# The mixture's fourth product moved behind the first slot's turn of probabilities, and its copy behind theirs

### What does this kernel compute?

```python
x = _layernorm(x + attn(x))            # linear attention, w1, quantised gelu, w2
q, k, v = x @ WQ, ctx @ WK, ctx @ WV   # 16 heads of width 8
scores = where(mask | future, -1e9, q k^T / sqrt(8))
x = _layernorm(x + (softmax(scores) v) @ WO)
shared = x @ W_shared.T
gate = softmax(x @ W_gate); w = top2(gate) / sum(top2(gate))
moe_out = w-weighted sum of (x @ W_expert.T)   # every expert has the same matrix
x = _layernorm(x + shared + moe_out + bias)
```

### Which lines change?

In slot 0 of a step, the tensor engine now turns the probabilities (8 transposes) before it waits for the mixture's bank and multiplies the fourth tile of group s - 2. The scalar engine likewise copies the turned probabilities out before it copies out that product. The number of instructions and their operands stay the same.

```diff
@@ scalar engine @@
             def phase3(s, p, slots=range(TG)):
                 nxt, prev, q = s + 1, s - 1, 1 - p
                 for t in slots:
+                    if exists(s):
+                        copy_pT(s * TG + t, t % 2)
                     if t == 0 and exists(s - 2):
                         collect((s - 2) * TG + TG - 1, TG - 1, p)
-                    if exists(s):
-                        copy_pT(s * TG + t, t % 2)
                     if t == 0 and exists(nxt):
                         copy_y(nxt)
@@ tensor engine @@
                         scores_close(s * TG + t + 1)
-                    if t == 0 and exists(s - 2):
-                        pe.wait_ge(moe_ready, (s - 2) * TG + 1)
-                        moe(s - 2, TG - 1)
                     if s == 0 and t == 0:
                         scores_close(1)
                     if exists(s):
                         turn_probabilities(s * TG + t, t)
+                    if t == 0 and exists(s - 2):
+                        pe.wait_ge(moe_ready, (s - 2) * TG + 1)
+                        moe(s - 2, TG - 1)
                     if t == 0 and exists(g):
                         after(pe, moe_ready, (s - 1) * TG - 1)
                         after(pe, v2_ready, g)
                         turn_y(g)
```

### What does the profiler show before the change?

How to read it: one execution, slowest core, us unless ns; L and a number is a source line. 1 busy time by engine, 2 the same in 40 slices (tenths; PEclk the granted TensorE clock), 3 DMA queues, 4 the chain that set the end, 5 groups by cost and what they waited for, 6 DMA issues and landing times.

```text
span 571.3 us, 23478 instructions
## 1 busy us (share of the span) xinstructions
PE 514.6 (90%) x9568; PEld 371.0 (65%) x9568; DVE 425.5 (74%) x1468; ACT 358.6 (63%) x643; POOL 347.7 (61%) x666
## 2 busy tenths in 40 slices
PE   2899999989999999988999999999999999999740
PEld 1677777767777777665666666666666666666530
DVE  2777777656777666565778898889888898889743
ACT  1565656657777778748657765677657666677320
POOL 6666666644577766631556666765776657765463
PEclk9999999999999999999999999999999999999775
DMA  6630000000000000011001011110111011100001
GB/s 165 178 100 2 3 2 3 2 3 1 1 2 1 2 1 2 1 40 27 26 3 48 5 49 50 49 27 26 49 50 47 7 49 49 50 22 3 23 18 37
DMA packets 24731, 17.47 MB, mean 31 GB/s; under 512 B 2096, under 2 KB 22448, under 8 KB 24624
## 3 DMA queue, kind: packets, MB, share of 16 engines
q1 hardware_dynamic: 24192, 15.90, 9.8%
q10 hardware_dynamic: 432, 0.07, 0.1%
HBM read 11.77 MB, written 4.19 MB: 28 GB/s over the span
## 4 chain that ended last, share of the span: by engine, by line
PE 74%; ACT 9%; DVE 7%; issue 7%; POOL 3%; DMA 1%; DVEq 0%; POOLq 0%; ACTq 0%
PE pair L1196 10%; PE pair L1160 9%; PE pair L1056 8%; PE pair L1242 7%; PE pair L1210 6%; PE pair L1051 6%; PE pair L1279 4%; PE pair L1270 3%; PE pair L1128 3%; ACT v L706 3%; PE pair L1298 3%; PE pair L1290 2%; PE pair L1228 2%; PE pair L1325 2%; ACT gel L718 2%
## 5 line engine op out<-in xcount | busy, mean ns | idle before, releaser
L725 ACT ACTIVATE gel<-pair 128x1024 f32<-128x1024 f32 x64 | 51.9, 810 | 63.0 <-PE pair L1242 63.0
L718 ACT ACTIVATE gel<-gel,row_scale 128x512 f32<-128x512 f32 x96 | 66.1, 720 | 33.1 <-DVE gel L943 20.7
L1210 PE MATMUL pair<-k_exp,qT 32*32 32x128 f32 (+1 forms) x2048 | 68.5, 327 | 0.2 <-PE pair L1210 0.2
L1196 PEld LDWEIGHTS pair<-w,gel 128*128 128x128 f32 x512 | 60.4, 192 | 8.0 <-issue 5.7
L1196 PE MATMUL pair<-w,gel 128*128 128x128 f32 x512 | 62.5, 276 | 1.0 <-ACT gel L651 1.0
L930 DVE TENSOR_REDUCE neg_max<-pair 128x16 f32<-128x1024 f32 x64 | 60.8, 950 | 1.6 <-PE pair L1210 1.3
L1160 PE MATMUL pair<-hT,w 128*128 128x512 f32 x128 | 58.2, 595 | 1.3 <-ACT lev L646 1.3
L1242 PE MATMUL pair<-ident,gel 128*128 128x128 f32 x384 | 56.1, 282 | 2.4 <-ACT gel L718 2.4
L526 POOL COPY v<-v 32x256 f32<-32x256 f32 x64 | 26.6, 416 | 51.3 <-ACT v L706 48.3
L1242 PEld LDWEIGHTS pair<-ident,gel 128*128 128x128 f32 x384 | 42.2, 141 | 21.1 <-issue 15.3
L514 POOL TENSOR_SCALAR k_exp<-k_sb,quad_mask 128x512 f32<-128x512 f32 x64 | 43.0, 687 | 6.0 <-issue 3.6
(11 more groups left out here) (127 smaller groups left out, 1231.4 us busy)
## 6 DMA issues: line engine op xcount, KB each, us to landing
X<-in_x SPq DMA_DIRECT2D x16, 256.0 KB, 3.0
cT<-in_ctx SPq DMA_DIRECT2D x16, 256.0 KB, 3.8
out_rows<-X SPq DMA_DIRECT2D x16, 256.0 KB, 2.5
mask_rows<-in_mask_early SPq DMA_DIRECT2D x16, 128.0 KB, 3.8
w<-in_L_attn_w SPq DMA_DIRECT2D x2, 256.0 KB, 3.4
w_kv<-in_L_attn_wk SPq DMA_DIRECT2D x1, 64.0 KB, 3.0
w_q<-in_L_attn_wq ACTq DMA_DIRECT2D x1, 64.0 KB, 2.6
w_kv<-in_L_attn_wv SPq DMA_DIRECT2D x1, 64.0 KB, 2.9
```

Source lines behind the costliest of these rows:

```text
L718: nc.scalar.activation(part, part, ACT.Exp, scale=row_scale[:, n:n + 1])\
L725: nc.scalar.activation(pT[par], flat[:, 0:GW] if n % 2 else flat, ACT.Copy)\
L1196: last = nc.tensor.matmul(bank(6 + q)[:, P * t:P * (t + 1)], gel[:, q, f, P * t:P * (t + 1)], w_2[:, f, :], start=(f == 0), stop=(f == NF ...
L1210: last = nc.tensor.matmul(pair[t % 2][b * QW:(b + 1) * QW, quad // 2, heads], qT[p][rows, batch + first:batch + first + QW], k_exp[p][rows ...
```

### How long did it take before?

| | |
|---|---|
| median of 3 runs | 574.67 us (572.77 to 655.31) |
| profiled execution | 573.05 us, span 571.3 us |
| TensorE matmul busy | 514.6 us (90%) |
| VectorE busy | 425.5 us (74%) |
| ScalarE busy | 358.6 us (63%) |
| GpSimd busy | 347.7 us (61%) |
| share of the chain that ended last | TensorE 74%, ScalarE 9%, VectorE 7% |
| mean granted clock of TensorE | 0.976 |

### What did the forecast say?

The prediction took the tensor engine as the limit in the third phase. Thirteen steps losing 0.30 us each (3.9 us), less 0.4 us saved in the fourteenth, made net +3.5 us: 578.0 us, range 573.0 to 581.5 us.

### What happened to the run time?

New time over old: 1.0053, so slower.

The changed kernel takes 575.89 us (median of 9 runs, 574.93 to 578.17). The kernel before, over 9 runs, takes 572.77 us; its one slow execution, of 655.31 us, is left out of the ratio. The ratio is 1.0053, with a 95% interval of [1.0038, 1.0069]: about 3.1 us slower. The profiled execution took 575.19 us with a span of 573.5 us.

What follows compares the result with a forecast made beforehand.

Steps and rivals of the forecast that it cites:

- The wait in front of the product can be filled: Head of each third-phase step: turns start right behind the scores, filling 0.43 us; seen alone, 14 steps give 6.0 us.
- The rival of the forecast: Product's copy finishes before the tensor engine reaches the key projection; most of 6.0 us kept, about 569 us; no separate chance.
- A new wait in front of the projection: Key projection (L1279) writes bank 5, so waits for the fourth product's copy behind the probabilities' copy; typical step 0.41 us later.
- The projection starts 0.30 us later in the mean step: Key projection, third phase: mean-step start 0.30 us later; 13 steps lose 3.9 us.
- The fourteenth step, without a projection, saves 0.4 us: The one step of 14 without a key projection has no new wait and saves 0.4 us.
- Nothing behind the projection takes the delay up: Tensor engine after the key projection: nothing waits there, so the 0.30 us shift stays in each of 13 steps.

### Why was the prediction right?

The forecast was 578.0 us (573.0 to 581.5), slightly slower by 3.5 us; the time was 575.89 us, slower by 3.1 us. Most of the 2.1 us between the two times is the level of the start: the sum was laid on a median of 574.67 us from 3 runs, and over 9 runs the kernel before takes 572.77 us.

**The main cause.** The kernel became slower because the projection of the keys writes the PSUM bank of the mixture's fourth product, and so waits for the scalar engine's copy of that product. The change put this copy behind the 1.02 us copy of the probabilities, so the tensor engine waits 0.56 us in each of 13 steps in front of the projection, where it had waited 0.43 us in front of the product before. In the mean step before, the projection started 2.28 us behind the end of the first slot's scores; with the change it started at 2.46 us, and without the dependence at 1.74 us. With that dependence taken away (the product in another bank, all else as in the change) the kernel took 568.48 us against 572.56 us for the kernel before; the same bank alone made the kernel before slower, 577.03 us.

**The wait in front of the product can be filled.** The prediction said the turns would take over the gap, worth 6.0 us by themselves. The gap did close: with the change, no wait stands in front of the product. The price was not right for the kernel, though. With the tensor engine's half alone (the scalar engine in its old order) the kernel took 570.56 us against 572.74 us, 2.2 us less; there the projection still waited about 0.25 us for the product's copy. With the whole change and the product in another bank, so that neither wait is left, it took 568.48 us against 572.56 us, 4.1 us less. A step then gained 0.56 us where it ran evenly (17.70 us from projection to projection for 18.26), more than the 0.43 us of the forecast, since the product also took 0.61 us without a wait in front of it and 0.71 us with one. But in some steps other waits took part of this back: the mean step gained 0.40 us. The rival of the forecast, about 569 us if the copy came in time, lies near the 568.48 us by luck: it took 6.0 us off a start that was 1.9 us too high.

**A new wait in front of the projection.** The prediction said that the projection of the keys would have to wait for the product's copy behind that of the probabilities. It held as to place and cause: 0.56 us of idle time, in each of the 13 steps. With the scalar engine's half alone, the tensor engine in its old order, the wait was 1.00 us a step and the kernel took 587.61 us, 14.9 us more than before. The two halves of the change thus work against each other.

**The projection starts 0.30 us later in the mean step.** The forecast had the projection 2.58 us behind the end of the scores; it came at 2.46 us, mainly since the two copies of the scalar engine overlap by 0.10 us (in the step shown the copy of the probabilities ends at 437.28 us and that of the product starts at 437.18). The hand-off from the copy to the projection, put at 0.1 us, was 0.11. Before the change the projection came at 2.28 us in the mean step (1.85 us and the mean wait of 0.43), so the start moved by 0.18 us. But a projection that starts after a wait took 1.10 us instead of 1.02, which adds 0.08. Together 0.26 us, about the growth of the step from 18.37 to 18.63 us. That the 0.30 us came so close is in part luck: the delay of the start was over-sized by 0.12 us (0.30 for 0.18), and the longer projection was not in the forecast. The Trainium skill, ScalarE: Activation LUTs, section "What ACT_TABLE_LOAD costs", says that back-to-back activations overlap by about 93 ns; this trace agrees, with 0.10 us.

**The fourteenth step, without a projection, saves 0.4 us.** This step of the prediction failed. The gap in front of the product closed there as well, but the transposes of the attention rows, which come next, then waited 0.97 us for the vector engine where they had waited 0.48 us. From the end of the scores to these transposes it was 2.50 us before (526.48 - 523.98) and 2.44 us after (530.29 - 527.85). The next matmuls, which open a tile's scores (L1228), came 3.23 us behind the end of the scores before (527.21 - 523.98) and 3.02 us after (530.87 - 527.85). So about 0.2 us was saved, half of the 0.4. In the kernel before:

```profile
523.53 0.45 PE L1210 MATMUL pair<-k_exp,qT 32*32 32x128 f32 x16
...
526.48 0.66 PE L1342 MATMUL pair<-ident,att 128*128 128x128 f32 x4 [0.48 <-DVE att L920]
527.21 0.41 PE L1228 MATMUL pair<-causal_bf,ident_bf 32*32 32x512 bf16 x8
```

In the kernel after:

```profile
527.40 0.45 PE L1210 MATMUL pair<-k_exp,qT 32*32 32x128 f32 x16
...
530.29 0.66 PE L1342 MATMUL pair<-ident,att 128*128 128x128 f32 x4 [0.97 <-DVE att L920]
530.87 0.41 PE L1228 MATMUL pair<-causal_bf,ident_bf 32*32 32x512 bf16 x8
```

**Nothing behind the projection takes the delay up.** It held: 13 x 0.26 = 3.4 us less 0.2 makes 3.2 us, and 3.1 us were measured. The forecast of 3.5 us (13 x 0.30 less 0.4) came near it with a loss and a saving that were both too large. The tensor engine works through its matmuls in the order of the program, so four ready transposes stood behind the waiting projection. The Trainium skill, TensorE: Matmul & The Clock Gate, section "The mechanism", puts it as "strict FIFO, no reordering" for matmuls; the trace of the changed kernel agrees: from 437.11 to 437.67 us no matmul ran, though the attention rows were ready at 437.00 (436.71 + 0.29).

```profile
436.71 0.29 DVE L920 TENSOR_TENSOR att<-pair,rec 128x128 f32<-128x128 f32 x1
```

In this step these rows came early. With these transposes put ahead of the projection, on top of the change, the kernel still took 574.85 us against 572.74 us for the kernel before: in most steps the vector engine finishes their rows only about when the product's copy ends, and the transposes waited for 0.60 us in their turn.

### What carries over to other kernels?

When work is moved on one engine to fill a wait, the buffer that the moved work writes has a next writer: work out when its copy ends in the new order, and compare that with the start of that next writer. Here the order of the copies on the scalar engine decided; with the same matmul order the kernel's time changed by -0.3% with the old order of copies, +0.5% with the new one, and -0.7% with the new one and another bank. A wait listed as "issue" can be a true wait for another engine, so read the program's waits beside it, and before work is used as a filler, check when its own inputs are ready.

### What did the runs show of the hardware?

After a wait, the pair of 128x512 matmuls of the key projection takes 1.10 us instead of 1.02. In the kernel before its weights were loaded from 434.63 us, 0.11 us ahead of the matmul at 434.74; with the change the load began at 437.64, only 0.03 us ahead of the matmul at 437.67, so the load stood in the wait as well:

```profile
434.63 0.30 PEld L1279 LDWEIGHTS pair<-cT,w_xk 128*128 128x128 f32 x2
...
437.64 0.30 PEld L1279 LDWEIGHTS pair<-cT,w_xk 128*128 128x128 f32 x2 [0.76 <-issue]
```

With the whole change and the product in another bank, where the projection has no wait, it took 1.02 us again.

The spans of the two profiled executions differ by 2.2 us and the medians by 3.1 us, because the tail was faster in the second. Near the end the tensor engine was often idle (before, 1.76 us and then 1.26 us in front of two groups of matmuls, between 533.45 and 537.20 us), and its granted clock then fell to 0.50 (the lower level, 1.2 GHz) in both. Before, the clock stayed low for the last group but one of the mixture's products, which took 3.56 us:

```profile
540.00:541.00 1.00, 1.00 (x37) 0.87 (x28) 0.74 (x7) 0.03 (x1) 0.00 (x0) 0.50 0.06 16
541.00:544.00 3.00, 3.00 (x10) 2.31 (x9) 0.53 (x4) 1.17 (x3) 2.46 (x6) 0.57 0.00 0
```

After, it was back at the upper level (2.4 GHz) for nearly all of them, and they took 2.04 us:

```profile
543.00:544.00 1.00, 1.00 (x41) 0.92 (x40) 0.83 (x5) 0.60 (x1) 0.00 (x0) 0.50 0.00 0
544.00:545.00 1.00, 1.00 (x16) 0.83 (x9) 0.71 (x7) 0.15 (x1) 0.06 (x1) 0.94 0.06 16
```

These are windows of each trace: from and to, length, busy time of TensorE, its weight loads, VectorE, ScalarE and GpSimd with their counts, then the granted clock, the DMA share and GB/s. From the last start of three products in the steps with scores to the end of the span it was 49.29 us before (571.3 - 522.01) and 47.63 us after (573.5 - 525.87), 1.7 us less. The first three products of the mixture had started 0.48 us later in the second (283.79 for 283.31), and from there to the last such start it took 3.38 us more (242.08 for 238.70); with the tail these make the 2.2 us. The shorter tail does not go with the change: it was 49.65 us with the whole change and the product in another bank, 48.92 us with the whole change and the transposes first, and 47.55 us with the tensor engine's half alone. So chance is the likelier cause, though these are single executions and do not prove it.
